# Value projection of all eight key-value heads moved ahead of the loop over groups

### What does this kernel compute?

```python
qkv = hidden_states @ w_qkv
q = qkv[..., :NH * D].reshape(B, S, NKV, G, D)
k = qkv[..., NH * D:NH * D + NKV * D].reshape(B, S, NKV, D)
v = qkv[..., NH * D + NKV * D:].reshape(B, S, NKV, D)
scores = jnp.einsum('bqhgd,bkhd->bhgqk', q, k) * scale
...
attn = jax.nn.softmax(scores + bias[None], axis=-1)
out = jnp.einsum('bhgqk,bkhd->bqhgd', attn, v).reshape(B, S, NH * D)
return out @ w_o
```

### What was edited?

The values of all groups are made ahead of the loop, after the first two pieces: 16 tiles (8 blocks of 128 tokens, two halves of the 1024 value columns) of 12 matmuls with 512 columns each. The weights for them are loaded in 8 transfers into the room of `probT` and split by ScalarE and VectorE into the room of `att_hi` and `att_lo`. ScalarE and VectorE take turns in copying the tiles from three PSUM banks to `val_all`. In the loop the "v" pieces are gone, and GpSimd copies each group's values from `val_all` to `val`. The diff is cut to its core.

```diff
@@
                                .then_inc(hi_done, 1)
-def attention_phase(nc, g, w_qkv, w_o, dist, coef):
+def attention_phase(nc, g, w_qkv, w_v, w_o, dist, coef):
@@
         p = Room(nc, st, "attn")
-        NB = GH + 2
-        KEY, VALUE = 0, 2
+        NB = GH + 1
+        KEY = 0
         RING = 2
+        VRING = 3
@@
         k_lo = p.sb("k_lo", [P, BATCH, SEQ], F32R)
+        val_all = p.sb("val_all", [P, TT, NKV, HD])
@@
         att_lo = p.sb("att_lo", [P, BATCH, GH, SEQ], F32R)
+
+        wv_raw = probT[:, :, :, :].rearrange("p a k n -> p (a k n)").rearrange("p (k n) -> p k n", k=HT)
+        wv_hi, wv_lo = [t[:, :, :, :].rearrange("p b h n -> p (b h n)").rearrange("p (k n) -> p k n", k=HT)
+                        for t in (att_hi, att_lo)]
+        VN = 2 * TT
@@
         def block_of(name):
-            return {"k": KEY, "v": VALUE, "q0": 1, "q1": 3, "q2": 4, "q3": 5}[name]
+            return {"k": KEY, "q0": 1, "q1": 2, "q2": 3, "q3": 4}[name]
+
+        def v_bank(n):
+            return (ps_t[0], ps_t[1], ps_o)[n % VRING]
+
+        def v_columns(n):
+            return slice(n // TT * 512, (n // TT + 1) * 512)
         PLACES = {
-            (0, 0): [("q1", 0)], (0, 1): [("v", 0)],
+            (0, 0): [("q1", 0)],
...
             (3, 0): [("k", 1)], (3, 1): [("q0", 1)],
-            (4, 0): [("q1", 1)], (4, 1): [("v", 1)],
+            (4, 0): [("q1", 1)],
@@
         FIRST = [("k", 0), ("q0", 0)]
-        SPLIT_SLOT = [4, 5, 6, 5, 6, 7]
+        SPLIT_SLOT = [4, 5, 5, 6, 7]
@@
         NP = len(order(False))
+        PER = [-(-NB // RING), NB // RING]
@@
             return SPLIT_ORDER.index(n) + 1
+
+        def raw_count(j, k):
+            return j * (16 * PER[k % RING]) + (k // RING + 1) * 16
@@
                 sp.dma_start(coef_sb[:, :], coef[0]).then_inc(coef_loaded, 16)
-                for k, n in enumerate(SPLIT_ORDER):
+                def load_first(k):
                     if k >= RING:
                         sp.wait_ge(wq_lo_done, k - RING + 1)
-                    sp.dma_start(wq_raw[k % RING][:, :, :], w_qkv[0, n]).then_inc(wq_loaded[k % RING], 16)
+                    sp.dma_start(wq_raw[k % RING][:, :, :], w_qkv[0, SPLIT_ORDER[k]])\
+                      .then_inc(wq_loaded[k % RING], 16)
+
+                for k in range(2):
+                    load_first(k)
+                for h in range(2):
+                    for c in range(HT):
+                        sp.dma_start(wv_raw[:, c, h * 512:(h + 1) * 512], w_v[c, :, h * 512:(h + 1) * 512])\
+                          .then_inc(wv_loaded[h], 16)
+                for k in range(2, NB):
+                    load_first(k)
@@
                     for k, n in enumerate(SPLIT_ORDER):
-                        sp.wait_ge(wq_lo_done, j * NB + NB + k - RING + 1)
+                        sp.wait_ge(wq_lo_done, j * NB + (NB + k - RING + 1 if k >= RING else NB))
@@
                     sp.wait_ge(wo_loaded[n], 16 * NKV * GH // RING)
-                    sp.wait_ge(wq_loaded[n], 16 * NKV * NB // RING)
+                    sp.wait_ge(wq_loaded[n], 16 * NKV * PER[n])
+                    sp.wait_ge(wv_loaded[n], 16 * HT)
@@
                                        ALU.subtract).then_inc(wq_lo_done, 1)
+
+                def keep_v(j, b):
+                    pool.tensor_copy(val[:, b, :, :], val_all[:, b * QT:(b + 1) * QT, ds(j, 1), :]
+                                     .rearrange("p t a n -> p t (a n)")).then_inc(val_done, 1)
@@
                     head_bias(h)
+                pool.wait_ge(v_dve, TT)
+                pool.wait_ge(v_act, TT)
+                keep_v(0, 0)
                 def body(j, last):
+                    pool.wait_ge(o_done, j * SLOTS + AHEAD)
+                    keep_v(j, 1)
@@
                             pool.wait_ge(coef_loaded, j * 16 + 32)
+                        if slot == GH + 1:
+                            pool.wait_ge(o_done, j * SLOTS + GH + AHEAD)
+                            keep_v(j + 1, 0)
@@
                     act.activation(dst, ps_piece[bank][:, :], ACT.Copy).then_inc(piece_hi, 1)
-                for k, n in enumerate(SPLIT_ORDER):
-                    act.wait_ge(wq_loaded[k % RING], (k // RING + 1) * 16)
-                    split_hi(k, n)
+                for k in range(2):
+                    act.wait_ge(wq_loaded[k % RING], raw_count(0, k))
+                    split_hi(k, SPLIT_ORDER[k])
+                for h in range(2):
+                    act.wait_ge(wv_loaded[h], 16 * HT)
+                    for c in range(HT):
+                        act.activation(wv_hi[:, c, h * 512:(h + 1) * 512], wv_raw[:, c, h * 512:(h + 1) * 512], ACT.Copy)\
+                           .then_inc(wv_hi_done, 1)
...
                     piece_to_hi(piece, e % 2)
+                for k in range(2, NB):
+                    act.wait_ge(wq_loaded[k % RING], raw_count(0, k))
+                    split_hi(k, SPLIT_ORDER[k])
+                for n in range(1, VN, 2):
+                    act.wait_ge(v_done, n + 1)
+                    act.activation(val_all[:, n % TT, n // TT * 4:n // TT * 4 + 4, :],
+                                   v_bank(n)[:, :].rearrange("p (h n) -> p h n", h=4), ACT.Copy).then_inc(v_act, 1)
@@
                             if SPLIT_SLOT[n] == i and not last:
-                                act.wait_ge(wq_loaded[k % RING],
-                                             j * (16 * NB // RING) + ((NB + k) // RING + 1) * 16)
+                                act.wait_ge(wq_loaded[k % RING], j * (16 * PER[k % RING]) + raw_count(1, k))
@@
                 dve.wait_ge(acc_clear, 1)
+                for n in range(2 * HT):
+                    h, c = n // HT, n % HT
+                    dve.wait_ge(wv_hi_done, n + 1)
+                    dve.tensor_tensor(wv_lo[:, c, h * 512:(h + 1) * 512], wv_raw[:, c, h * 512:(h + 1) * 512],
+                                      f32(wv_hi[:, c, h * 512:(h + 1) * 512]), ALU.subtract).then_inc(wv_lo_done, 1)
...
                     piece_lo(piece, e % 2)
+                for n in range(0, VN, 2):
+                    dve.wait_ge(v_done, n + 1)
+                    dve.tensor_copy(val_all[:, n % TT, n // TT * 4:n // TT * 4 + 4, :],
+                                    v_bank(n)[:, :].rearrange("p (h n) -> p h n", h=4)).then_inc(v_dve, 1)
@@
                                 piece_lo(piece, e % 2)
-                            elif name == "v":
-                                dve.wait_ge(piece_done, j * NP + e + 1)
-                                dve.tensor_copy(val[:, b, :, :], ps_piece[e % 2][:, :]
-                                                .rearrange("p (k n) -> p k n", k=QT)).then_inc(piece_free, 1)
@@
                     n, b = block_of(name), b % BATCH
-                    if name == "v":
-                        for q in range(QT):
-                            rows = slice((b * QT + q) * P, (b * QT + q + 1) * P)
-                            for c in range(HT):
-                                mm = mm3(pe, bank[:, q * P:(q + 1) * P], g.xnT_hi[:, c, rows], g.xnT_lo[:, c, rows],
-                                         wq_hi[:, n, c, :], wq_lo[:, n, c, :], c == 0, c == HT - 1)
-                    else:
-                        cols = slice(b * SEQ, (b + 1) * SEQ)
-                        for c in range(HT):
-                            mm = mm3(pe, bank[:, :], wq_hi[:, n, c, :], wq_lo[:, n, c, :], g.xnT_hi[:, c, cols],
-                                     g.xnT_lo[:, c, cols], c == 0, c == HT - 1)
+                    cols = slice(b * SEQ, (b + 1) * SEQ)
+                    for c in range(HT):
+                        mm = mm3(pe, bank[:, :], wq_hi[:, n, c, :], wq_lo[:, n, c, :], g.xnT_hi[:, c, cols],
+                                 g.xnT_lo[:, c, cols], c == 0, c == HT - 1)
                     mm.then_inc(piece_done, 1)
+
+                def all_values(n):
+                    rows, cols = slice(n % TT * P, (n % TT + 1) * P), v_columns(n)
+                    if n % TT == 0:
+                        pe.wait_ge(wv_lo_done, (n // TT + 1) * HT)
+                    if n >= VRING:
+                        pe.wait_ge((v_dve, v_act)[(n - VRING) % 2], (n - VRING) // 2 + 1)
+                    for c in range(HT):
+                        mm = mm3(pe, v_bank(n)[:, :], g.xnT_hi[:, c, rows], g.xnT_lo[:, c, rows], wv_hi[:, c, cols],
+                                 wv_lo[:, c, cols], c == 0, c == HT - 1)
+                    mm.then_inc(v_done, 1)
...
                     project(piece, ps_piece[e % 2])
+                for n in range(VN):
+                    all_values(n)
+                pe.wait_ge(v_dve, TT)
+                pe.wait_ge(v_act, TT)
@@
                         if i % GH == 0:
-                            pe.wait_ge(piece_free, j * NP + ready(("v", b), last))
+                            pe.wait_ge(val_done, j * BATCH + b + 1)
@@
     k = w_qkv[:, NH * HD:NH * HD + NKV * HD].reshape(HT, P, NKV, 1, HD)
```

(19 more changed lines are left out.)

### What does the profiler show before the change?

The page is one execution under the profiler, slowest core; times in us unless marked ns, Lnnn a source line. Parts: engine busy times, 40 slices in busy tenths (PEclk is TensorE's granted clock), DMA queues, the critical chain, the costliest instruction groups (busy, mean ns, idle before and its releaser), DMA issues. The chain is left out here.

```text
span 3485.5 us, 50029 instructions
## 1 busy us (share of the span) xinstructions
PE 3161.4 (91%) x15852; PEld 2496.1 (72%) x15852; DVE 1876.4 (54%) x3703; ACT 1486.3 (43%) x2664; POOL 891.0 (26%) x682
## 2 busy tenths in 40 slices
PE   7999999999697499999999999999999999999957
PEld 5777877778586367777777777777777777777745
DVE  4556555555442265555556556556556555546532
ACT  4334333333351264454454454454454454544421
POOL 2111111110000042432332333332433433423310
PEclk9999999999798599999999999999999999999966
DMA  2101001000120221111111111111111111111001
GB/s 65 29 21 30 21 22 30 22 27 7 57 72 25 75 66 46 39 53 50 39 48 55 39 48 54 37 44 55 42 42 55 44 38 55 45 38 52 25 25 42
DMA packets 92098, 146.42 MB, mean 42 GB/s; under 512 B 23089, under 2 KB 23969, under 8 KB 91617
## 3 DMA queue, kind: packets, MB, share of 16 engines
q1 hardware_dynamic: 91856, 143.50, 14.1%
HBM read 136.38 MB, written 7.08 MB: 41 GB/s over the span
## 5 line engine op out<-in xcount | busy, mean ns | idle before, releaser
L1545 POOL TENSOR_TENSOR scan_w_lo<-scan_w_raw,scan_w_hi 128x512 fp32r<-128x512 f32 x288 | 399.7, 1388 | 791.9 <-ACT scan_w_hi L1600 791.9
L87 PE MATMUL scan_ps_a<-all_xnT_hi,scan_w_hi 128*128 128x512 f32 x1152 | 499.8, 434 | 46.9 <-DVE scan_cv L1697 27.1
L1697 DVE SCALAR_TENSOR_TENSOR scan_cv<-scan_ps_a,scan_conv,scan_cv 128x511 f32<-128x511 f32 (+2 forms) x480 | 359.0, 748 | 192.5 <-ACT scan_cv L1628 181.2
L88 PE MATMUL scan_ps_a<-all_xnT_lo,scan_w_hi 128*128 128x512 f32 x1152 | 458.9, 398 | 0.0
L89 PE MATMUL scan_ps_a<-all_xnT_hi,scan_w_lo 128*128 128x512 f32 x1152 | 458.1, 398 | 0.0
L1885 PEld LDWEIGHTS scan_ps_y<-scan_xdt,scan_dec 128*128 128x128 f32 x2048 | 257.2, 206 | 94.9 <-DVE scan_tmp L1732 57.4
L1885 PE MATMUL scan_ps_y<-scan_xdt,scan_dec 128*128 128x64 f32 x2048 | 268.4, 293 | 48.7 <-DVE scan_tmp L1732 26.5
L87 PEld LDWEIGHTS scan_ps_a<-all_xnT_hi,scan_w_hi 128*128 128x128 f32 x1152 | 223.7, 194 | 110.5 <-issue 55.1
L1713 DVE TENSOR_TENSOR scan_dec<-scan_dec,scan_cb 128x512 f32<-128x512 f32 x256 | 183.4, 757 | 212.7 <-ACT scan_dec L1657 211.8
L89 PEld LDWEIGHTS scan_ps_a<-all_xnT_hi,scan_w_lo 128*128 128x128 f32 x1152 | 222.0, 193 | 49.9
L88 PEld LDWEIGHTS scan_ps_a<-all_xnT_lo,scan_w_hi 128*128 128x128 f32 x1152 | 223.1, 194 | 42.4
(11 more groups left out here) (233 smaller groups left out, 7110.7 us busy)
## 6 DMA issues: line engine op xcount, KB each, us to landing
scan_w_raw<-in_m_w_in SPq DMA_DIRECT2D x288, 256.0 KB, 2.6
scan_wo_raw<-in_m_w_out SPq DMA_DIRECT2D x64, 256.0 KB, 2.7
attn_wq_raw<-in_w_qkv SPq DMA_DIRECT2D x48, 256.0 KB, 2.7
attn_wo_raw<-in_w_o SPq DMA_DIRECT2D x32, 256.0 KB, 2.8
all_acc<-in_w_gate_up SPq DMA_DIRECT2D x24, 256.0 KB, 2.7
m_cs_l<-cs_scratch SPq DMA_DIRECT2D x192, 4.0 KB
all_acc<-in_w_down SPq DMA_DIRECT2D x11, 256.0 KB, 2.7
first_x<-in_x SPq DMA_DIRECT2D x8, 256.0 KB, 4.8
```

The lines of the kernel that those rows point to most:

```text
L87: pe.matmul(out, l_hi, r_hi, start=start, stop=False)
L88: pe.matmul(out, l_hi, r_lo, start=False, stop=False)
L1545: pool.tensor_tensor(w_lo[w % RING][:, :, :], w_raw[w % RAW][:, :, :], f32(w_hi[w % RING][:, :, :]), ALU.subtract).then_inc(w_lo_done, 1)
L1697: ins = dve.scalar_tensor_tensor(out=cv[n % 2][:, k:SEQ], in0=bank[:, 0:SEQ - k], scalar=conv_sb[:, n, CONV_K - 1 - k:CONV_K - k], in1=cv[ ...
```

### How fast was the old version?

| | us |
|---|---|
| median of three runs | 3499.75 |
| lowest and highest run | 3488.73, 3499.86 |
| span of the profiled execution | 3485.5 |
| TensorE matmul busy | 3161.4 (91%) |
| VectorE busy | 1876.4 (54%) |
| ScalarE busy | 1486.3 (43%) |
| GpSimd busy | 891.0 (26%) |
| attention loop, first scores to last projection | about 41 to 890 |

### What was expected?

TensorE was taken to bound the attention loop: 85 us leave it, 40 come ahead, so 45; less 23 in slot 0 and 4 in slot 4, 18 us are won. Forecast 3482 us, range 3462 to 3499.

### What happened to the run time?

Change in run time: +0.8%.

| | before | after |
|---|---|---|
| median us | 3496.09 (4 runs) | 3518.21 (4 runs) |
| lowest to highest | 3488.73 to 3499.86 | 3516.34 to 3529.51 |
| span of the profiled execution | 3485.5 | 3514.6 (its own time 3516.34) |
| first score to the end of attention | 41.4 to 891.0 | 85.4 to 905.9 |
| from there to the end | 2594.5 | 2608.7 |

The kernel became slower: the ratio of after to before is 1.008, 95% interval 1.0057 to 1.0103. Of the 29 us between the two profiled executions, 15 lie in the attention phase and 14 behind it, in code that the change does not touch. Both are single executions; the kernel before, run 25 more times, took between 3481.41 and 3516.03 us.

What follows compares the result with a forecast made beforehand.

Steps and rivals of the forecast that it cites:

- 85 us of v matmuls leave the loop: Attention loop: sixteen v pieces of 48 narrow matmuls, 5.31 us each, leave TensorE's work, 85 us in all.
- 40 come ahead of it: Ahead of the loop: 16 tiles of 12 wide matmuls take 44 us; with changed waits the loop starts about 40 later.
- 23 do not come out in slot 0: Slot 0: TensorE must wait for VectorE's first bias of slot 1; 3.2 us lost in seven groups, 1 in the first.
- 4 not in slot 4: Slot 4: it becomes like slots 1 and 2, with waits of about 0.5 us, 4 us in all.
- A time of 3525 us: Slots 0, 1, 4: VectorE and ScalarE fall behind, nearly all 85 us return as waits; slower by over 0.3%: 0.08.
- the last copy: Start of the loop: its first score waits about 0.9 us for the last copy from PSUM.
- The saved wait of 3.56 us: Start of the loop: the first score no longer waits 3.56 us for the first q piece.
- The 1.5 us that a TensorE at full clock was to save: Start of the loop: TensorE is already warm by then, which saves perhaps 1.5 us more.
- only 2.1 would be won: Slot 0 into slot 1: of the v piece's 5.31 us about 2.1 are won and 3.2 lost waiting for VectorE.
- A loss of 0.5 us: Slot 4 without its v piece: waits of about 0.5 us, as in slots 1 and 2.
- VectorE's late entry (2.66 us idle at the head of each repeated group): Head of each loop repeat: VectorE enters 2.66 us late, which the v piece of slot 0 also covers.

Runs made afterwards that it cites:

- run 25: Not a label, but part of "run 25 more times": the kernel before, unchanged, took between 3481.41 and 3516.03 us in these runs.

### Why was the prediction wrong?

**The outcome and its main cause.** A gain of 18 us (to 3482 us) was predicted; the kernel took 3518.21 us against 3496.09 before. Inside attention, making the values ahead of the loop instead of in it was about neutral, and what made the kernel slower there is that the change moved the loop in VectorE's program. By the profiled executions: the values made ahead of the loop put its first score from 41.5 to 85.4 us, 43.9 us later. With the pieces that make the values ("v pieces") merely left out of the kernel before, the loop shrank from 849.6 to 807.2 us, 42.4 us. These two cancel to 1.5 us. But the loop of the kernel after takes 820.5 us, 13.3 us more than that, and 43.9 − 42.4 + 13.3 = 14.8 us is the whole difference of the attention phase. Of those 13.3 us 12 lie in the six repeated groups. They go with a second standstill of VectorE, 1.7 to 1.9 us in each of these groups, and with the half clock that followed TensorE's waits (20.5 us of it with v left out, 41.0 after). Two shifts show that the place of VectorE's loop is what brings the standstill: with VectorE's loop 32 instructions further on and nothing else changed, the kernel after took 3497.16 us (ratio to before 0.9993) and its loop 800.8 us; with the loop of the kernel before moved to the place that it has in the kernel after, the second standstill appeared there and attention became 8 us longer. No kernel had the loop of the kernel after at the place of the kernel before, so the 13.3 us as such are a difference between two kernels and not a run of their own.

**The prediction's sum, term by term.** It said: 85 us of v matmuls leave the loop, 40 come ahead of it, 23 do not come out in slot 0 and 4 not in slot 4, so 18 are won. Measured in the kernel after: 43.9 ahead of the loop (4 more); slots 0 and 1 of the eight groups took 146.95 us before and 147.6 after, so of their 42.5 us of v matmuls nothing came out and 43 were lost (20 more); slot 4 lost 11 (7 more); and one stretch at half clock late in the last group cost nearly 2. That is 18 − 33, a loss of 15. The term that failed most is the 23 us of slot 0. With v only left out, it was about 32, the half clock included; the rest of the 43 came with the shift. A time of 3525 us, given a chance of 0.08, was named for the case that nearly all 85 us return as waits. The time came near that, but 56 of the 85 us returned: all of them in slots 0 and 1, and only 11 of 42 in slot 4.

**The price of the values ahead of the loop (40 us) was nearly right.** It was 43.9: 192 matmuls about 0.234 us apart are 45 us and not 44, the first piece started 1.25 us later, and the last copy cost a wait of 1.11 us where 0.9 was assumed. The saved wait of 3.56 us was as predicted. The 1.5 us that a TensorE at full clock was to save did not come: both kernels have one stretch of 3.4 us at half clock in slots 0 and 1 of the first group.

**That most of slot 0's v piece would not come out was right, its reason only in part.** It was predicted that of its 5.31 us only 2.1 would be won, as VectorE comes late into the group and TensorE may run only two score tiles ahead of it. With v left out, slots 0 and 1 together went from 18.15 to 15.9 us in the one repeated group with no stretch at half clock: 2.2 us. But in the last group of that same kernel, where VectorE came only 0.73 us late, the two slots took 15.4 us, and so they did where VectorE's loop stood 32 instructions further on and no group began late: the lateness was worth only 0.5 us of the 3.2 us held back, and it came in six groups, not seven. And with 48 matmuls put back into slot 0 of the kernel after, 42 us of TensorE's work, the loop became only 3.4 us longer, since they filled a wait and ended the half clock.

**The first step that failed: the clock was taken as full throughout.** In five of the six repeated groups with v left out, the two slots took 17.4 to 17.6 us, since TensorE, after waiting for VectorE several times, went on at 1.2 GHz. The loop of the kernel before has 3.4 us at half clock, the one with v left out 20.5, the kernel after 41.0, and the kernel with the 48 matmuls put back 0. With VectorE's loop 32 instructions further on, slots 0 and 1 took 17.0 us with one such stretch of 3.4 us and 15.4 without, so a stretch cost about half its length; by that, the kernel after lost some 19 us in this way, an estimate that is high where TensorE also waited within a stretch. Which groups the clock falls in was not explained: in that same kernel it fell in four of eight groups with the same timing ahead of it. The Trainium skill, "TensorE: Matmul & The Clock Gate", "Part 1: The HAM clock gate", describes this gate of TensorE's clock between 1.2 and 2.4 GHz; the trace agrees in both levels: a granted clock of 0.50 with wide matmuls 0.43 us apart, and of 1.00 with 0.23 us.

**The second: slot 4 was taken for a slot without cover.** A loss of 0.5 us was assumed; it shrank by 3.95 us and not by 4.8. In seven of the groups the sum weighted by the values now waits 1.1 us for ScalarE's copy of the transposed probabilities.

**The third: VectorE's late entry (2.66 us idle at the head of each repeated group) was taken as a constant of the loop.** It was read as part of slot 0, and the step left out that it depends on where the loop lies in VectorE's program. The change put 16 instructions ahead of that loop (by the trace's records). Its body, 306 records in the trace, then stood so that after the late entry of 2.70 us only one bias tile was issued before VectorE stood still again. Moved 32 instructions further, it showed neither: the entry was 0.72 us late, and the DMA queue that fetches instructions moved nothing in the six repeated groups, where the kernel after and the kernel before fetched five packets of 8 KB in each. In the kernel before, the late entry cost next to nothing: slots 0 and 1 took 18.15 us with it and 18.27 in the last group, which has none. All this fits a program that comes in blocks: a body that lies in two blocks needs no new one on the jump back, a body over three needs its first again, and a body that starts a few instructions ahead of a block's end needs two in a row. The Trainium skill, "Runtime: NRT & Kernel Launch", section "Instruction fetch mechanics", says that most engines hold two lines of 256 instructions each and that a jump to a place outside them stalls until the page is fetched. The runs agree so far: some 306 instructions can lie in two such lines or touch three. Where exactly the borders lie was not measured, so the account by blocks is argued; that the place decides, and that the fetches go with the late entry, is shown.

**What stays open.** By the medians, about 7 us more than the 15 of the attention phase were lost, by the ratio 13, and the profiled executions differ by 14 us behind attention, in unchanged code of which 12 are in the Mamba layer. The smaller scratch room alone did nothing (ratio 0.9995). In seven profiled kernels this remainder took 2594 to 2628 us, and its time at half clock goes along: 386 us of it at 1.2 GHz in the kernel before (2594.5 us), 403 in the kernel after (2608.7), 457 with v left out (2627.6). 71 us more at half clock and 33 us more of time go together. But each is a single execution, and the kernel before by itself ran from 3481.41 us at a mean granted clock of 0.947 to 3516.03 us at 0.936 in 25 runs. So a difference of this size behind attention needs no cause in the change. What moves the clock there, the place of a program or the moment at which waits fall, was not settled.

### What carries over to other kernels?

Before work is taken off the bounding engine, look at what the other engines do meanwhile: work that fills a wait costs little, and 42 us of matmuls could be put back for 3.4 us of the loop. When a loop has a hardware jump, look for an "issue" idle of some us at its head on each engine and count the instructions ahead of it, as an edit far from it can add or end such a standstill. Short waits strewn over a dense stretch can cost a fall of the clock on top of themselves. Before a difference in code that was not touched is given a cause, compare it with the spread of one and the same kernel.

### What did the runs show of the hardware?

- A place in the program is worth time: 32 idle semaphore increments ahead of VectorE's loop took 19.7 us off the attention loop (820.5 to 800.8 us), by ending a late entry of 2.7 us and a second standstill of 1.7 to 1.9 us in six repeats.
- The releaser named for such a second standstill was TensorE, whose scores had been issued more than 4 us before. The DMA view shows that instructions were being fetched meanwhile: five packets in each repeated group, and none where VectorE's loop was moved 32 instructions on.
- In one group of the kernel after, TensorE's clock fell to half behind three waits of 0.92, 1.38 and 0.40 us, and not once in the loop where 48 matmuls filled the end of slot 0. The same timing does not always bring a fall: it came in four groups of eight.
- One kernel's own time went from 3481 to 3516 us in 25 runs, in step with its mean granted clock, 0.947 to 0.936.
